# A vision tower with routed experts: every tile of seven batches ahead of the last batch's rows, their sums beside the last tiles, the setup as a stream

### Which function is being tuned?

```python
# x: (8, 512, 64, 2); B, L, D = 8, 512, 128
h = tok(x)                       # four softmax attentions of width 8 a batch -> (8, 512, 128)
h = concat([cls_tok, h], axis=1) # 513 rows a batch
z = layernorm(h)
h = h + attn(z)                  # 8 heads, sigmoid(((z Wq) * s + bias) (z Wk)^T) z, DK = 64
y = layernorm(h)
vals, idx = top_k(softmax(y @ Wr + br), 2)          # of 8 experts
for e in range(8):                                  # F = 512
    h = h + weight(e) * (relu(y @ W1[e] + b1[e]) @ W2[e] + b2[e])
```

### What was edited?

Full tiles of seven batches have 56 places (`EARLY`). Behind them come 8 part-filled tiles with what these seven batches left over, known with batch 6's routing, so that 64 tiles (`LAST`) need nothing of the last batch. The last batch starts at a new tile of each expert: 8 places for full tiles and 8 part-filled ones, 80 tiles in all. Blank rows are written twice, behind batch 6 and behind batch 7. The part-filled tiles have their experts by their number; the last seven experts' weights are kept for the first seven of the last 16 tiles. Reading `Z` and summing are steps of the plan: batches 0 to 6 beside the last tiles, through four buffers in the place of the softmax's exponentials, and batch 7 and the class rows behind the last tile. The setup's six steps are a stream of their own beside the first tokens. SyncE loads the first batch's input first; ScalarE's queue loads `wqk`, the constants and `wv`, and the first product waits for `wqk` and the input alone. Lengths, spans and shares of the weaving are other numbers.

```diff
-CAP = (THR + 1) * TILE
+CAP = (THR + 2) * TILE
-NFULL = 2 * TOK // TILE
-NT = NFULL + EX
+EARLY = 2 * L * (B - 1) // TILE
+NFULL = EARLY + 2 * (L + B) // TILE
+LAST = EARLY + EX
+NT = NFULL + 2 * EX
-STAGES = [0] + [(2 * L * (b + 1) - EX * (TILE - 1) + TILE - 1) // TILE for b in range(1, B - 1)] + [NFULL]
-PARTIAL = STAGES[B - 2]
+STAGES = [0] + [(2 * L * (b + 1) - EX * (TILE - 1) + TILE - 1) // TILE for b in range(1, B - 2)] + [EARLY, NFULL]
+KNOWN = STAGES[:B - 2] + [LAST, NT]
...
-FIRST_HALF = parse("""
-    k q v0 setup0 v1 max0 max1 max2 max3 setup1 max4 max5 max6 max7 setup2 neg shift setup3 rcp setup4 setup5
-""" + EXPS)
+SETUP = parse("setup0 setup1 setup2 setup3 setup4 setup5")
...
+SUMS = parse("zin0 zin1 zin2 zin3 sum0 zin4 sum1 zin5 sum2 zin6 sum3 sum4 sum5 sum6")
...
-SHARE = [0, 5, 11, 17, 23, 36]
+SHARE = [0, 5, 11, 17, 23, 31]
...
     if k == "tk":
-        return [("xp", 0, n)] + [("mix", 0, n - 2)] * (n > 1)
+        return [("xp", 0, n)] + [("mix", 0, n - 2)] * (n > 1) + [("setup", 5, 0)] * (n == 0)
+    if (k, i, n) == ("av", 0, 0):
+        return [("setup", 1, 0)]
+    if (k, i, n) == ("norm", 0, 0):
+        return [("setup", 2, 0)]
+    if (k, i) == ("setup", 0):
+        return [("v", 1, 0)]
...
     if k == "ft":
-        return [("schd", 0, min(b for b in range(B) if i < (NT if b == B - 1 else STAGES[b])))]
+        return [("schd", 0, min(b for b in range(B) if i < KNOWN[b]))] + [(k, i - 1, B)] * (i > 0)
+    if k in ("fu", "fy"):
+        return [(k, i - 1, B)] * (i > 0)
+    if k == "zin" and i == 0:
+        return [("fy", LAST + 2, B), ("at", 1, B - 1)]
...
-    streams = [([(k, i) for k, i in FIRST_HALF], 0, -0.6, 0.0)]
+    streams = [(TOKENS, 0, *span("first", 0)), (SETUP, 0, *span("setup", 0))]
...
-    streams.append((experts(SHARE[B - 3], PARTIAL), B, *span("last gap", B)))
-    streams.append((experts(PARTIAL, NT), B, B + 0.5, B + 1.5))
-    return with_loads(weave(*streams)) + [("sum", b, B) for b in range(B + 1)]
+    streams.append((experts(SHARE[B - 3], LAST), B, *span("last gap", B)))
+    streams.append((experts(LAST, NT), B, *span("last tiles", B)))
+    streams.append((SUMS, B, *span("sums", B)))
+    return with_loads(weave(*streams)) + [(k, b, B) for k in ("zin", "sum") for b in range(B - 1, B + 1)]
...
-            for dst, src in FIRST:
-                sp.dma_start(dst, src).then_inc(first_in, 16)
             sp.dma_start(xin[:], A["xT"][0]).then_inc(xin_ready, 16)
...
-                if i == PARTIAL:
-                    sp.wait_ge(blank_done, 16 * EX)
-                at = NT + (NFULL + i - PARTIAL if PARTIAL <= i < PARTIAL + EX else full_at(i))
+                if i in (EARLY, LAST):
+                    sp.wait_ge(blank_done, 16 * EX * (1 + (i == LAST)))
+                at = NT + tile_at(i)
...
-                elif kind == "sum":
+                elif kind == "zin":
+                    if i in (0, B - 1):
+                        tiles = LAST if i == 0 else NT
+                        for k in range(RBUF):
+                            sp.wait_ge(sc_done[k], 16 * ((tiles - 1 - k) // RBUF + 1))
                     if i == 0:
-                        for k in range(RBUF):
-                            sp.wait_ge(sc_done[k], 16 * ((NT - 1 - k) // RBUF + 1))
+                        wait(sp, xe_used, 2 * LT * B)
+                    if ZBUF <= i < B:
+                        wait(sp, sum_ready, i - ZBUF + 1)
...
+            act.dma_start(wqk[:], A["wqk"]).then_inc(wqk_in, 16)
+            for dst, src in FIRST:
+                act.dma_start(dst, src).then_inc(first_in, 16)
...
-                    v.tensor_tensor(done, done, inc, ALU.add)
+                    link(v.tensor_tensor(done, done, inc, ALU.add))
+                    if b == B - 2:
+                        link(v.tensor_scalar(done, done, 1.0, None, ALU.add))
+                        link(v.tensor_scalar(pre[:, 0, :], pre[:, 0, :], 0.0, None, ALU.mult))
+                        link(v.tensor_scalar(pre[0:1, 0, :], done, float(TILE), None, ALU.mult))
```

More of the change, by code:

```diff
@@ L95, in constants @@
     return c
-RING, XRING, TRING, OUTS = 6, 8, 8, 4
+RING, XRING, TRING, OUTS, ZBUF = 6, 8, 8, 4, 4
 HALVES, PAIRS = 2, H // 2
@@ L129 @@
 CLASS = parse("cls0 clp0 cls1 cls2 clp2 cls3 clp3 cls4 cls5 clp5 cls6")
[L130 to L140, removed]
@@ L141 @@
-SHARE = [0, 5, 11, 17, 23, 36]
+SUMS = parse("zin0 zin1 zin2 zin3 sum0 zin4 sum1 zin5 sum2 zin6 sum3 sum4 sum5 sum6")
+LENGTH = {'k': 2.5, 'q': 2.0, 'v': 3.6, 'max': 0.5, 'neg': 2.5, 'shift': 5.5, 'rcp': 0.54, 'exp': 2.32, 'av': 0.73, 'ot':
+          0.0, 'norm': 3.0, 'ln1': 5.0, 'xT': 3.0, 'xp': 3.06, 'tk': 0.89, 'tq': 0.82, 'qp': 0.59, 'kp': 1.0, 'tanh': 2.85,
+          'use': 3.3, 'at': 0.28, 'mix': 1.55, 'mid': 2.1, 'lnb': 4.0, 'yT': 5.1, 'logits': 2.43, 'topa': 1.96, 'topb':
+          2.18, 'topc': 5.0, 'topd': 2.61, 'rank': 1.5, 'pos': 1.27, 'scha': 0.22, 'schb': 0.42, 'schc': 1.6, 'schd': 0.65,
+          'cls': 16.54, 'clp': 1.19, 'setup': 1.46, 'zin': 1.0, 'sum': 2.0, 'ft': 2.69, 'fu': 2.07, 'fy': 4.2}
@@ new lines @@
+LONG = {('v', 1): 4.0, ('max', 7): 3.6, ('av', 0): 0.0, ('av', 2): 0.0, ('av', 4): 0.0, ('av', 6): 0.0, ('av', 7): 3.0,
+        ('tanh', 2): 0.0, ('tanh', 4): 0.0, ('tanh', 8): 0.0, ('tanh', 10): 0.4, ('tanh', 12): 0.24, ('tanh', 14): 0.08,
+        ('kp', 1): 3.4, ('v', 2): 9.32, ('v', 7): 2.72, ('exp', 0): 3.3, ('exp', 2): 1.5, ('tanh', 1): 4.19, ('qp', 4):
+        0.84, ('qp', 1): 0.26, ('kp', 7): 6.01, ('v', 3): 0.09, ('v', 6): 2.88, ('kp', 6): 1.76, ('qp', 6): 4.2, ('kp', 5):
+        4.22}
@@ L144, in experts @@
+SPANS = {'first': (-0.714, -0.22), 'setup': (-0.525, -0.046), 'proj': (-0.035, 0.518), 'heads': (0.205, 1.029), 'tokens':
+         (0.055, 0.972), 'route': (1.06, 1.553), 'experts': (-0.04, 1.12), 'class': (-0.45, 0.05), 'last route': (0.056,
+         0.38), 'last gap': (0.0, 0.55), 'last tiles': (0.4, 1.0), 'sums': (0.55, 1.0)}
+SHARE = [0, 5, 11, 17, 23, 31]
 def experts(first, end):
@@ L170, in needs @@
     if k == "cls" and i == 5:
-        return [("pos", 0, B - 2)]
+        return [("schd", 0, B - 2)]
     if k == "mix" and n == B - 1:
@@ L223, in with_loads @@
         if s[0] == "schd":
-            known = NT if s[2] == B - 1 else STAGES[s[2]]
-            if known == NT:
-                out.append(("blanks", 0, B))
+            known = KNOWN[s[2]]
+            if s[2] >= B - 2:
+                out.append(("blanks", s[2] - (B - 2), B))
         out.append(s)
@@ L241, in kept, with tile_at @@
 def kept(i):
-    return PARTIAL <= i < PARTIAL + EX - 1
+    return LAST <= i < LAST + EX - 1
 def weights_at(i):
-    return i if i < PARTIAL else i - EX + 1
-def full_at(i):
-    return i if i < PARTIAL else i - EX
+    return i if i < LAST else i - EX + 1
+def tile_at(i):
+    if i < EARLY:
+        return i
+    return NFULL + i - EARLY if i < LAST + EX else i - 2 * EX
 PLAN = plan()
@@ L365, in build @@
         ones = con[:, C_ONES:C_ONES + P]
-        zb = qk[:].bitcast(F32).rearrange("p a j l -> p (a j l)").rearrange("p (b t s d) -> p b t s d", b=B, t=LT, s=2)
+        zb = xe[:].rearrange("p k l -> p (k l)").rearrange("p (b t s d) -> p b t s d", b=ZBUF, t=LT, s=2)
         fk = qk[:].bitcast(F32).rearrange("p a j l -> p (a j l)")[:, 0:(EX - 1) * FW].rearrange("p (e c) -> p e c", c=FW)
         qh, ql, kh, kl = (qk[:, k, :, :] for k in range(4))
-        S = Y
+        S, S0 = AC, Y
         wqT, wkT = (te[0:DK, 2 * k:2 * k + 2, :].rearrange("p a (h d) -> p (a h) d", d=P) for k in range(2))
         wq32 = h1[:, 0, :, :].rearrange("p t d -> p (t d)")
-        FIRST = ((con[:, 0:C_W], A["consts"][:, 0:C_W]), (wqk[:], A["wqk"]), (wv[:], A["wv"]))
+        FIRST = ((con[:, 0:C_W], A["consts"][:, 0:C_W]), (wv[:], A["wv"]))
         SMALL = ((wqT, A["wqT"]), (wkT, A["wkT"]), (wr[:], A["wr"]), (brb[:], A["brb"]), (ag[:], A["ag"]),
@@ L376, in build @@
                  (biasT[DK:P, :], A["biasT"]), (clsr[:], A["cls"]), (yT[:], A["wk"]), (con[:, C_W:R_W], A["consts"][:, C_W:R_W]))
-        first_in, consts_in, xin_ready = sem("first_in"), sem("consts_in"), sem("xin_ready")
+        first_in, consts_in, xin_ready, wqk_in = sem("first_in"), sem("consts_in"), sem("xin_ready"), sem("wqk_in")
         pool_set, blank_ready, blank_done = sem("pool_set"), sem("blank_ready"), sem("blank_done")
@@ L405, in weights_of @@
         def weights_of(i):
-            return fk[:, i - PARTIAL, :] if kept(i) else fw[:, weights_at(i) % FBUF, :]
+            return fk[:, i - LAST, :] if kept(i) else fw[:, weights_at(i) % FBUF, :]
         def wait(eng, s, k):
@@ L468, in tile_weights, with blanks @@
                     before = r - FBUF
-                    wait_read(sp, ("fy", before if before < PARTIAL else before + EX - 1, B))
-                if i == PARTIAL + EX - 1:
-                    src = fwd[EX - 1, :, :]
+                    wait_read(sp, ("fy", before if before < LAST else before + EX - 1, B))
+                if EARLY <= i < LAST + EX:
```

(43 more changed lines are left out.)

### Where does the old version spend its time?

The page is one execution under the profiler, slowest core; times in us unless marked ns, Lnnn a source line. Parts: engine busy times, 40 slices in busy tenths (PEclk is TensorE's granted clock), DMA queues, the critical chain, the costliest instruction groups (busy, mean ns, idle before and its releaser), DMA issues.

```text
span 788.4 us, 12669 instructions
## 1 busy us (share of the span) xinstructions
PE 672.7 (85%) x3950; PEld 411.7 (52%) x3950; DVE 388.1 (49%) x1187; ACT 451.1 (57%) x907; POOL 169.0 (21%) x202
## 2 busy tenths in 40 slices
PE   5785799889879989998999899989999997679850
PEld 3633433543534364456545654565467667678750
DVE  3515623751575376347634763476346634623325
ACT  1542785676487567745775577567755663225430
POOL 2000000004103000422041104110412443344330
PEclk9577699879979997999799979997999999769995
DMA  8500000000000601222032202220224458745948
GB/s 231 121 0 2 13 1 1 14 1 28 1 14 27 209 15 38 65 71 72 23 99 71 78 19 93 75 71 15 93 73 122 128 186 295 236 133 162 292 146 318
DMA packets 35759, 72.02 MB, mean 91 GB/s; under 512 B 7092, under 2 KB 18910, under 8 KB 35696
## 3 DMA queue, kind: packets, MB, share of 16 engines
q1 hardware_dynamic: 30112, 60.64, 25.6%
q0 software_dynamic: 4416, 8.48, 3.1%
q10 hardware_dynamic: 1168, 2.10, 0.7%
HBM read 60.03 MB, written 16.42 MB: 97 GB/s over the span
## 4 chain that ended last, share of the span: by engine, by line
PE 63%; issue 14%; DVE 9%; ACT 7%; DMA 3%; POOL 3%; SPq 1%; POOLq 0%; DVEq 0%; ACTq 0%
PE W L1206 12%; PE W L1266 8%; PE W L1271 7%; PE AC L1218 7%; PE Y L1228 5%; ACT W L635 4%; DVE nm L932 3%; PE W L1129 3%; PE W L1131 2%; PE W L1130 2%; POOL Xs L569 2%; PE W L1177 2%; PE W L1147 2%; PE W L1154 2%; PE W L1151 2%
## 5 line engine op out<-in xcount | busy, mean ns | idle before, releaser
L643 ACT ACTIVATE te<-W 128x1024 f32<-128x1024 f32 x128 | 131.5, 1031 | 47.6 <-PE W L1206 46.0
L1206 PE MATMUL W<-qk 64*128 64x512 f32 x768 | 132.6, 454 | 14.0 <-ACT W L635 12.2
L698 ACT ACTIVATE hs<-W,fw 128x128 f32<-128x128 f32 x260 | 74.4, 369 | 87.7 <-PE W L1266 85.9
L606 POOL DMA_INDIRECT Z<-ys,fr x72 | 72.0, 1000 | 231.6 <-DVE ys L1059 219.2
L1206 PEld LDWEIGHTS W<-qk 64*128 64x128 f32 x768 | 68.8, 200 | 53.2 <-issue 21.1
L635 ACT ACTIVATE W<-W,nm 128x512 f32<-128x512 f32 x128 | 84.8, 668 | 16.2 <-DVE nm L932 15.6
L1266 PE MATMUL W<-fx,fw 128*128 128x128 f32 x520 | 77.2, 295 | 15.6 <-issue 12.2
L629 ACT ACTIVATE xe<-W 128x1024 f32<-128x1024 f32 x64 | 65.1, 1030 | 34.4 <-PE W L1177 34.4
L932 DVE TENSOR_REDUCE nm<-W 128x2 f32<-128x1024 f32 x64 | 75.9, 1223 | 14.9 <-PE W L1163 13.9
L1266 PEld LDWEIGHTS W<-fx,fw 128*128 128x128 f32 x520 | 68.5, 204 | 27.2 <-issue 26.1
L569 POOL DMA_INDIRECT Xs<-rows,posu x64 | 61.6, 963 | 95.9 <-DVE posu L773 78.5
(11 more groups left out here) (237 smaller groups left out, 973.0 us busy)
## 6 DMA issues: line engine op xcount, KB each, us to landing
fw<-fwd SPq DMA_DIRECT2D x65, 578.0 KB, 4.4
fr<-Xs SPq DMA_DIRECT2D x72, 65.0 KB, 2.2
fwd<-in_w SPq DMA_DIRECT2D x2, 2048.0 KB, 15.1
qk<-Z SPq DMA_DIRECT2D x8, 512.0 KB, 7.8
qk<-fwd SPq DMA_DIRECT2D x7, 578.0 KB, 7.8
xin<-in_xT SPq DMA_DIRECT2D x8, 256.0 KB, 2.7
out<-te ACTq DMA_DIRECT2D x8, 256.0 KB, 4.2
Z<-ys,fr POOLq DMA_INDIRECT x72, 3.6
```

What stands on the lines that cost most here:

```text
L606: g.indirect_dma_start(Z, bass.IndirectOffsetOnAxis(ap=fr[:, i % RBUF, P:P + 1].bitcast(U32), axis=0), ys[:, i % YBUF, :], None, bounds_ch ...
L643: a.activation(te[:, at:at + 2, :], W[:, slot(s):slot(s) + 2, :], ACT.Tanh, scale=0.5 * float(DK) ** -0.5).then_inc(w_read[slot(s)], 1)
L698: ins = a.activation(hs[:, i % 2, f, :], W[:, slot(s), tile(f)], ACT.Relu, bias=weights_of(i)[:, FW_B1 + f:FW_B1 + f + 1])
L1206: ins = mm(W[:, slot(s, r), :], kp[head, j, tile(t)], qp[head, j, :], start=part == 0, stop=part == 2)
```

### How fast was the old version?

| | before |
|---|---|
| median of 3 runs (lowest to highest) | 789.66 us (787.76 to 795.16) |
| the profiled execution, its span | 791.34 us, 788.4 us |
| TensorE matmul busy | 672.7 us (85%) |
| TensorE weight load busy | 411.7 us (52%) |
| ScalarE busy | 451.1 us (57%) |
| VectorE busy | 388.1 us (49%) |
| GpSimd busy | 169.0 us (21%) |
| DMA | 72.02 MB, mean 91 GB/s |
| the chain that ended last | TensorE 63%, issue 14%, VectorE 9%, ScalarE 7%, DMA 3%, GpSimd 3% |

### What happened to the run time?

Slower: a run takes 1.5% more time than it did.

The change made the kernel slower: 802.87 us (median of four runs, 799.65 to 804.42) against 789.16 us for the kernel before beside it. The ratio is 1.0154, with a 95% interval of 1.0092 to 1.0215. The interval leaves out 1, and at a time before of 786 to 789 us the ratio makes about 12 us more. The profiled execution has a span of 801.3 us, against 788.4.

The account below looks back on a forecast made before the run. It took TensorE to bound the middle and the weights' traffic to pace the late tiles. Its terms, -8 - 18 + 20 + 4 - 13 = -15, and up to 7 us more from the clock gave 767 us, 8 times in 10 between 752 and 782.

Parts of the forecast that it names:

- Front: First batch's start: setup as its own stream hides behind the first softmax, first products skip constants' loads; 8 us less.
- Eight tiles: Late tile stretch: 80 tiles in place of 72, 2.5 us each at the weights' traffic's pace, add 20 us.
- Tail: From the first sum's read to the last store: only one batch and the class rows remain, about 13 us less.
- Sums beside the tiles: Late tile stretch: the sums' reads and stores share the transfers with the weights' traffic, adding 4 us.
- The stretch after the last batch's heads: After the last heads: 64 tiles known a batch earlier fill idle time and end lost clock, say 18 us less.
- The clock: At the front and after the heads: half clock would also vanish, up to 7 us more gained.
- The path to slower that I had named: SyncE queue stalls tiles behind last-routing and sum-buffer waits; gap and tail not won, about 800 us; slower by over 1% 0.07.

### Why was the prediction wrong?

I forecast 767 us, between 752 and 782; it took 802.87 us. The main cause of the slowdown is the eight more tiles: put alone into the kernel before they cost 20.5 us (ratio 1.0261), while the front, put in alone, gave back 11.3 us (ratio 0.9856). The two other parts are the tiles known a batch earlier, meant to fill the stretch after the last batch's heads, and the sums moved from the tail to the last tiles. From them I had expected 27 us, the clock aside, and they returned nothing measurable: 12.1 us of loss in all, less 20.5, plus 11.3, leaves them 2.9 us on the wrong side, well within the intervals.

- Front, the setup hidden behind the first softmax, "8 us less": the mechanism was right and the size a little small. The first projection starts at 58.0 us in place of 69.0, and the front put alone into the kernel before took 11.3 us off its time (7.6 to 14.9).
- Eight tiles, "20 us": measured 20.5 us (16.3 to 24.7). I had the price, and the error isn't here. In the changed kernel's last 147 us each tile more stands with 2.4 us of TensorE's time, and with the eight tiles put in alone the DMA engines are up to 0.94 busy.
- Tail, from the last tile's second product to the end, "13 us less": it shrank by 13.1 us, from 24.6 to 11.5 us.
- Sums beside the tiles, "4 us" for sharing the transfers: this term was mis-sized. Without the seven batches' sums the changed kernel took 787.25 us, 11.2 us less by the ratios, so they take from the tiles nearly all that the tail gives back. I counted only their traffic. I left out an order: a sum waits for its read on VectorE (7.80 us for the first), the next tile's copy stands behind it, and TensorE waits 6.32 us and then works at half clock, 2.05 us in place of 0.89 to 1.13 for a product. SyncE's order is in it too: the chain that ended last runs for 10 us, up to 763.07 us, through its issues of row loads, sums' reads and weights' loads in turn. And so is the traffic: a weights' load among these reads took 7.74 us, where the median of all is 4.7. The Trainium skill, "DMA: Bandwidth & Descriptors", section "Issuing engines are not separate DMA queues", says that transfers started from several engines run on the same 16 DMA engines and interleave. The trace agrees, with the sums' reads and the weights on SyncE's queue and the stores on ScalarE's in one window that is 0.84 busy.
- The stretch after the last batch's heads, where TensorE stands idle between tiles, "64 tiles are known a batch earlier and fill it, say 18 us" (its parts, 6 + 6 + 4 of idle time and 4 of clock, make 20): this step failed. TensorE's idle time from the last heads to the last tile rose from 23.7 to 38.3 us, and of these 38.3 only 13.3 stand beside the sums. I took the idle time for a lack of tiles. In the kernel before that is a part of it: TensorE waits 5.2 us for the rows of the first tile that needs the last routing. But 64 known tiles don't cure it, since the change keeps the last routing's own work in queues that run in order. Eight row scatters in a row on GpSimd, 1.27 us from one to the next, hold up the scatters of tiles, whose buffers the next loads need; SyncE waits up to 6.1 us for one. Eight blank rows' writes then hold SyncE for 8.4 us, and all loads with it, and TensorE waits 6.18 us. With both left out the changed kernel took 10.6 us less and the one before 8.8 us less. These are upper bounds, as in both the last tiles' results were no longer written, and in the kernel before the tiles that need the last routing could also start earlier. A tile that is known but can't be loaded fills nothing.
- The clock, "up to 7 us more" at the front and after the heads: it did not come. The mean granted clock of the profiled execution is 0.893 after and 0.889 before. It averages 0.84 from 695 to 729.5 us after, and with the scatters and blank rows out it is 1.00 in the same part of the work. At the front it is still 0.50 from 16 to 32 us and from 52 to 60 us, where it was 0.50 from 20 to 48 us before.

The path to slower that I had named, SyncE's order stalling the tiles so that neither gap nor tail is won, at about 800 us, ended near the measured time, and I gave slower by over 1% a chance of 0.07, far too small. That it named 800 us is in part luck: the tail was won, and the tiles beside the sums lost it again. Nor were its two waits the ones that counted: between 695 and 729.5 us all that SyncE waited for was tiles' scatters, 9.1 us, and for free sum buffers it waited 0.8 us in all.

What stays open: right behind the last heads TensorE stands idle in both kernels, 4.55 us at one stroke before and 5.50 us after, beside the load of 4 MB of weights that are kept for later tiles, with the DMA engines 1.00 and 1.03 busy. That this load causes it was read from the traces and not tried. Nor is it settled how the loss beside the sums divides between VectorE's order, SyncE's order and the traffic, or how much of the kernel before's idle time is blocked queues and how much a lack of tiles.

### What carries over to other kernels?

Before counting idle time as room for other work, follow the chain from its end: if it ends in a queue's issue or a ring of buffers, work that needs the same queue won't fit in. Work added to make an order possible, here eight tiles for 20.5 us, was paid in full, so price it alone first. And a reduction put beside a pipeline should come behind its transfer by more than the transfer's worst time, since an engine that takes its work in order passes the wait on to everything behind, as VectorE did here. A later place for the sums was not tried, only leaving them out.

### What did the runs show of the hardware that I had not expected?

A DMA whose address comes from a register costs SyncE about 1.1 us, the register's load and the issue together: eight blank rows' writes take 8.4 us, while seven loads with fixed addresses take 4.46 us in the kernel before. Where the blank rows were spread over the tiles each write landed in 2.7 us (median), and the total changed by nothing that can be measured. The section of the Trainium skill named above, "Issuing engines are not separate DMA queues", also says that the time to start a DMA is usually small beside the transfer. Here it isn't: about 1.1 us to start stand beside 2.7 us from issue to landing, and the eight starts together held up the loads for 8.4 us.

Behind idle times of 6.18 and 6.32 us TensorE's next products ran at the lower of its two clock levels, 1.2 GHz: 2.04 and 2.05 us for eight matmuls that take 1.06 us at the full clock in the same timeline (0.89 where the chain leaves out overlaps). The four products behind the first of these stalls took 2.04, 1.91, 1.91 and 1.30 us, so this stall cost, by an estimate from these times, 2.9 us more than its own length.
